# Attention loops in another order, and value products of a tile's two batches issued in turn

## The edit

The steps of both attention loops are put in another order. A step now does on TensorE: the transposes of tile n, two to four projections of the group that is needed next, both halves of the value products of tile n, the scores of tile n+1, both halves of the output projection of tile n, and two or three further projections. The output projection of a tile no longer reaches into the next step. The second half of the value products writes the two projection banks (b_proj) instead of b_pv; what it waits for is that the last two projections have been read from these banks. The banks of the self attention projections are made in another order, and ScalarE, VectorE, GpSimd and the DMA queue follow. Within the value products the loop over the batches is now the innermost one: the first term of batch 0, the first term of batch 1, the second term of batch 0, and so on. The number of matmuls and their shapes stay. Cut to its core:

```diff
-PLAIN_BANKS = (1, 4, 5, 8, 9, 10, 11)
+PLAIN_BANKS = (1, 10, 11, 4, 5, 8, 9)
+BANK_ORDER = (0, 1, 2, 3, 6, 7, 10, 11, 4, 5, 8, 9)
+EVEN_READY, EVEN_NEXT, ODD_READY = (2, 3, 6), (7, 10, 11), (4, 5, 8, 9)
...
+        def value_bank(ph, half, b, t, n):
+
+            if half == 0:
+                return b_pv[b]
+            if ph == SELF and type(n) is int and n == TILES - 1:
+                return b_score[b]
+            return b_proj[1 - b if ph == SELF and t % 2 else b]
+
+        def ready_and_next(it, t):
+
+            ready = it * 2 + t // GT + 1
+            return ready, ready + t % 2
...
-            return b_proj[(j + (1 if ph == SELF else 0)) % 2]
+            return b_proj[j % 2 if ph == CROSS else (BANK_ORDER.index(j) + 1) % 2]
...
             def transpose_probs(ph, n, t):
                 s = att[ph]
                 pe.wait_ge(s["probs"], 2 * n + 2)
-                need(pe, s["u_hi"], 4 * n)
-                need(pe, s["u_lo"], 4 * n)
+                used = 4 * n - 2 if type(n) is not int or n > 0 else 0
+                need(pe, s["u_hi"], used)
+                need(pe, s["u_lo"], used)
...
-            def prob_v(ph, n, t, half):
+            def prob_v(ph, n, t, half, ready=None):
                 s = att[ph]
                 if half == 0:
                     pe.wait_ge(s["pT_hi"], 2 * n + 2)
@@ -768,21 +766,25 @@
                     else:
                         pe.wait_ge(s["v_lo"], n + 1)
                         wait_read(pe, n_group(n, t), KPAIR + NPAIR + t % GT)
+                if half == 1 and ph == SELF and type(n) is int and n == TILES - 1:
+                    pe.wait_ge(s["shifted"], 2 * TILES)
                 for b in range(2):
-                    if half == 1:
-                        pe.wait_ge(s["u_hi"], 4 * n + b + 1)
-                        pe.wait_ge(s["u_lo"], 4 * n + b + 1)
-                    rows = slice(b * S, (b + 1) * S)
-                    if ph == CROSS:
-                        last = mm3(b_pv[b][:], lambda l: V[rows, t, l, 0:DV],
-                                   lambda l: PT[rows, l, half * 512:(half + 1) * 512], first=True, final=True)
-                    else:
-                        for a in range(2):
-                            c, kv = half * 512 + a * 256, half * 2 + a
-                            last = mm3(b_pv[b][:, a * 256:(a + 1) * 256],
-                                       lambda l: V[rows, t, l, kv * HD:(kv + 1) * HD],
-                                       lambda l: PT[rows, l, c:c + 256], first=True, final=True)
-                    last.then_inc(s["pv_ps"], 1)
+                    if half == 1 and is_there(ready, GROUPS):
+                        if ph == CROSS:
+                            pe.wait_ge(s["proj_ev"], PROJ[ph] * ready + (7 if t % 2 else 3) + b)
+                        else:
+                            wait_read(pe, ready, (ODD_READY if t % 2 else EVEN_READY)[b - 2])
+                width = 512 if ph == CROSS else 256
+                for a in range(512 // width):
+                    c = half * 512 + a * width
+                    dims = slice(0, DV) if ph == CROSS else slice((half * 2 + a) * HD, (half * 2 + a + 1) * HD)
+                    for i, (v, p) in enumerate(((0, 0), (0, 1), (1, 0))):
+                        for b in range(2):
+                            rows = slice(b * S, (b + 1) * S)
+                            last = mm(value_bank(ph, half, b, t, n)[:, a * width:(a + 1) * width], V[rows, t, v, dims],
+                                      PT[rows, p, c:c + width], start=i == 0, stop=i == 2)
+                            if i == 2 and a == 512 // width - 1:
+                                last.then_inc(s["pv_ps"], 1)
...
-            def step(ph, it, t):
-                n = it * STEPS + t
-                gs = it * 2
-                group_of[t] = gs + t // GT
+            def cross_step(it, t):
+                ph, n = CROSS, it * STEPS + t
+                group_of[t] = it * 2 + t // GT
+                ready, next_ = ready_and_next(it, t)
                 transpose_probs(ph, n, t)
-                final = ph == SELF and type(n) is int and n == TILES - 1
+                if t % 2 == 0 and is_there(ready, GROUPS):
+                    slot = (t // GT + 1) % 2
+                    uses_of[slot] = (it + (t // GT + 1) // 2) * 16 + 16
+                    transpose_ctx(ready, slot)
+                if is_there(ready, GROUPS):
+                    for j in ((6, 7) if t % 2 else (2, 3)):
+                        project_pair(ph, ready, j)
+                prob_v(ph, n, t, 0)
+                prob_v(ph, n, t, 1, ready)
+                if t % 2 and is_there(next_, GROUPS):
+                    transpose_rows(ph, next_)
+                if is_there(n + 1, TILES):
+                    scores(ph, n + 1, it * 2 + (t + 1) // GT, (t + 1) % STEPS)
+                project_out(ph, n, 0)
+                project_out(ph, n, 1)
+                if is_there(next_, GROUPS):
+                    if t % 2:
+                        rows_are_there(ph, next_)
+                    for j in ((0, 1) if t % 2 else (4, 5)):
+                        project_pair(ph, next_, j)
+
+            def self_step(it, t):
+                ph, n = SELF, it * STEPS + t
+                group_of[t] = it * 2 + t // GT
+                ready, next_ = ready_and_next(it, t)
+                final = type(n) is int and n == TILES - 1
+                transpose_probs(ph, n, t)
                 if final:
                     transpose_chunk(0)
-                ahead = gs + (t // GT + 2 if t % 2 else t // GT + 1)
-                if t % 2:
-                    if is_there(ahead, GROUPS):
-                        transpose_rows(ph, ahead)
-                elif ph == CROSS and is_there(ahead, GROUPS):
-                    slot = (t // GT + 1) % 2
-                    uses_of[slot] = (it + (t // GT + 1) // 2) * 16 + 16
-                    transpose_ctx(ahead, slot)
+                if is_there(ready, GROUPS):
+                    if t % 2:
+                        spread_factors(ready)
+                    project_banks(ready, ODD_READY if t % 2 else EVEN_READY)
+                prob_v(ph, n, t, 0)
+                prob_v(ph, n, t, 1, ready)
+                if t % 2 == 0 and is_there(ready, GROUPS):
+                    square_sums(ready)
+                if t % 2 and is_there(next_, GROUPS):
+                    transpose_rows(ph, next_)
                 if is_there(n + 1, TILES):
-                    scores(ph, n + 1, gs + (t + 1) // GT, (t + 1) % STEPS)
-                if is_there(ahead, GROUPS):
-                    (first_work if t % 2 else second_work)(ph, ahead)
-                prob_v(ph, n, t, 0)
-                if ph == SELF and t % 2 == 0 and is_there(ahead, GROUPS):
-                    spread_factors(ahead)
-                if type(n) is not int or n > 0:
-                    project_out(ph, n - 1, 1)
-                prob_v(ph, n, t, 1)
+                    scores(ph, n + 1, it * 2 + (t + 1) // GT, (t + 1) % STEPS)
+                if is_first(n):
+                    pe.wait_ge(pr["hi_s"], 8)
+                    pe.wait_ge(pr["lo_wo"], WO_PIECES)
                 project_out(ph, n, 0)
                 if final:
                     pe.wait_ge(pr["rt_w"], 1)
                     router(0, 0)
-                if ph == SELF and t % 2 and is_there(ahead, GROUPS):
-                    square_sums(ahead)
-
-            def attention(ph):
-                transpose_rows(ph, 0)
-                if ph == CROSS:
-                    transpose_ctx(0, 0)
-                first_work(ph, 0)
-                if ph == SELF:
-                    square_sums(0)
-                second_work(ph, 0)
-                transpose_rows(ph, 1)
-                if ph == CROSS:
-                    scores(ph, 0, 0, 0)
-                    first_work(ph, 1)
-                else:
-                    pe.wait_ge(att[SELF]["hT_hi"], 2)
-                    pe.wait_ge(att[SELF]["hT_lo"], 2)
-                    first_keys(1)
-                    scores(ph, 0, 0, 0)
-                    first_queries(1)
-                    square_sums(1)
-                    pe.wait_ge(pr["hi_s"], 8)
-                    pe.wait_ge(pr["lo_wo"], WO_PIECES)
+                project_out(ph, n, 1)
+                if is_there(next_, GROUPS):
+                    if t % 2:
+                        first_keys(next_)
+                    else:
+                        project_banks(next_, EVEN_NEXT)
...
-            def u_high(ph, n, half):
+            def u_high(ph, n, half, t=None):
                 s = att[ph]
                 for b in range(2):
                     act.wait_ge(s["pv_ps"], 4 * n + 2 * half + b + 1)
                     copy(U[:, half, 0, :, b * S:(b + 1) * S],
-                         b_pv[b][:].rearrange("p (h c) -> p h c", h=NPAIR)).then_inc(s["u_hi"], 1)
+                         value_bank(ph, half, b, t, n)[:].rearrange("p (h c) -> p h c", h=NPAIR)).then_inc(s["u_hi"], 1)
```

(187 more changed lines are left out.)

311 lines of the change are left out of this document (87 added, 224 removed).

## What the kernel has to compute

```
x = x + cross(layernorm(x), ctx)          # 16 heads of 128, 8 kv heads, context rows of 128
x = x + block(layernorm(x))

def cross(h, c):                          # weights Wq, Wk, Wv, Wo
    q, k, v = h @ Wq, c @ Wk, c @ Wv
    a = softmax(mask(q k^T / sqrt(128)))  # 64 x 64 per batch and head
    return (a v) @ Wo

def block(x):
    h = rmsnorm(x, ln1_w)
    q, k, v = rmsnorm(h @ wq), rmsnorm(h @ wk), h @ wv     # 16 heads, 4 kv heads
    q, k = rope(q), rope(k)                                # first 64 dimensions of a head
    x1 = x + (softmax(causal(q k^T / sqrt(128))) v) @ wo
    h2 = rmsnorm(x1, ln2_w)
    # 8 experts, the two best per row, silu(h2 wg) * (h2 wu), then wd
    return x1 + experts(h2)
```

## The kernel as it stood

| what | before |
| --- | --- |
| time, median of 3 runs | 1767.64 us (1766.38 to 1769.42) |
| the profiled execution: time, span | 1766.91 us, 1765.1 us |
| TensorE matmuls busy (PE) | 1696.6 us, 96% of the span, 12005 matmuls |
| TensorE weight loads busy (PEld) | 1532.1 us, 87% |
| VectorE (DVE), ScalarE (ACT), GpSimd (POOL) busy | 1271.7, 791.1, 645.0 us |
| the cross attention loop, stretch 50 to 400 us | PE busy 344.84 of 350 us |
| the self attention loop, stretch 780 to 1150 us | PE busy 363.87 of 370 us |
| granted TensorE clock in both stretches | 1.00 |
| longest waits of PE, by whom it waited for | keys on DVE 11.5 us in 15 waits; query copies on DVE 6.1 us in 11; U on DVE 4.6 us in 6; row sums on DVE 3.3 us in 16 |

### One profiled run, no edit

One profiled execution on the slowest core, in us unless ns is written; L12 is line 12 of the kernel. 1 busy time (PEld: TensorE's weight loads), 2 busy tenths in 40 slices (PEclk: granted clock), 3 DMA queues, 4 the chain that ended last, 5 costly groups with the idle time before them and its releaser, 6 DMA issues.

```text
span 1765.1 us, 35101 instructions
## 1 busy us (share of the span) xinstructions
PE 1696.6 (96%) x12005; PEld 1532.1 (87%) x12005; DVE 1271.7 (72%) x3002; ACT 791.1 (45%) x1636; POOL 645.0 (37%) x504
## 2 busy tenths in 40 slices
PE   6999999999999997899999999999999999999998
PEld 6898988988988877799999999999999987888887
DVE  4577777767777676677676777777677678877776
ACT  4444444444444443344444444444444454444443
POOL 0111111111111107554445554444455516656655
PEclk8999999999999998999999999999999999999999
DMA  5000100100100041111111111111111141121100
GB/s 173 3 28 28 43 27 27 39 27 27 42 27 31 26 161 31 43 48 40 49 44 40 48 48 37 43 46 39 45 48 48 33 132 34 37 69 40 36 13 24
DMA packets 102445, 80.37 MB, mean 46 GB/s; under 512 B 9696, under 2 KB 100964, under 8 KB 101860
## 3 DMA queue, kind: packets, MB, share of 16 engines
q1 hardware_dynamic: 102372, 79.42, 15.5%
HBM read 41.64 MB, written 16.78 MB: 33 GB/s over the span
## 4 chain that ended last, share of the span: by engine, by line
PE 85%; DVE 8%; issue 2%; ACT 2%; DMA 1%; POOL 1%; SPq 1%; DVEq 0%; POOLq 0%; ACTq 0%
PE b_proj L516 29%; PE b_out L516 22%; PE b_score L516 17%; PE b_pv L516 11%; PE b_pv L756 3%; PE b_misc L516 2%; ACT prob L1078 1%; PE b_misc L595 1%; DVE keys L1532 1%; DMA xin<-in_x_dram 1%; DVE qT L1718 1%; ACT k_sq L1044 1%; DVE k_sq L1694 0%; DVE weights L1658 0%; DVE summed L1458 0%
## 5 line engine op out<-in xcount | busy, mean ns | idle before, releaser
L516 PE MATMUL b_proj<-hT,weights 128*128 128x256 f32 x3456 | 435.3, 286 | 11.6 <-DVE keys L1532 11.5
L516 PEld LDWEIGHTS b_proj<-hT,weights 128*128 128x128 f32 x3456 | 422.8, 193 | 14.4 <-issue 14.1
L516 PE MATMUL b_out<-weights,U 128*128 128x512 f32 (+1 forms) x2048 | 396.3, 347 | 3.3 <-DVE summed L1459 3.3
L516 PEld LDWEIGHTS b_out<-weights,U 128*128 128x128 f32 x2048 | 314.8, 190 | 75.9 <-issue 16.3
L1781 POOL TENSOR_TENSOR prob<-prob,sm 128x512 f32<-128x512 f32 x128 | 143.2, 1139 | 560.2 <-DVE sm L1429 373.2
L516 PE MATMUL b_score<-keys,qT 128*128 128x64 f32 (+1 forms) x2048 | 237.7, 275 | 0.0
L516 PEld LDWEIGHTS b_score<-keys,qT 128*128 128x128 f32 x2048 | 234.2, 192 | 0.1
L1310 DVE TENSOR_TENSOR U<-b_pv,U 128x512 fp32r<-128x512 f32 x256 | 164.5, 684 | 93.5 <-ACT U L970 93.0
L970 ACT ACTIVATE U<-b_pv 128x512 fp32r<-128x512 f32 x256 | 139.9, 596 | 146.0 <-PE b_pv L516 145.1
L970 ACT ACTIVATE qT<-b_proj,norm_w 128x256 f32<-128x256 f32 x256 | 107.0, 470 | 134.6 <-PE b_proj L516 134.6
L516 PE MATMUL b_pv<-PT,V 64*128 64x256 f32 (+1 forms) x1152 | 154.7, 339 | 7.3 <-DVE U L1310 4.6
(11 more groups left out here) (168 smaller groups left out, 2365.6 us busy)
## 6 DMA issues: line engine op xcount, KB each, us to landing
mask_rot<-qT SPq DMA_DIRECT2D x256, 64.0 KB, 2.0
xin<-in_x_dram SPq DMA_DIRECT2D x16, 256.0 KB, 2.8
res<-in_x_dram SPq DMA_DIRECT2D x16, 256.0 KB, 2.9
x_scratch<-summed SPq DMA_DIRECT2D x32, 128.0 KB, 1.9
y_scratch<-ln_out SPq DMA_DIRECT2D x32, 128.0 KB, 2.0
xin<-y_scratch SPq DMA_DIRECT2D x16, 256.0 KB, 2.7
res<-y_scratch SPq DMA_DIRECT2D x16, 256.0 KB, 2.8
mask_rot<-keys SPq DMA_DIRECT2D x64, 64.0 KB, 2.0
```

Source lines behind the costliest of these rows:

```text
L516: return nc.tensor.matmul(dst, lhsT, rhs, start=start, stop=stop, skip_group_check=True)
```

## On the chip

The kernel now needs 3.0% more time.

The changed kernel takes 1818.67 us (median of 4 runs, 1816.63 to 1830.4) against 1767.44 us of the kernel before: ratio 1.030, 95% interval 1.0262 to 1.0339. It is 51 us slower, where 34 us faster was forecast.

A forecast was written before the change was run, and what follows sets the result against it. The prediction took TensorE to bound both attention loops, so the end moves by what its own work shrinks: 1767.6 - 22 (cross) - 16 (self) + 3 (new order) = about 1733 us, range 1705 to 1762.

The forecast's parts named there:

- Both loops are bound by TensorE: Both attention loops: matmuls busy 344.84 of 350 us in cross, 363.87 of 370 us in self attention, at full clock.
- The matmuls of two batches run side by side: Value products: batches use different rows and banks; in turn, about 0.8 us a half in cross, 1.0 us in self attention.
- This saves 22 us in cross and 16 us in self attention: Value products in turn: 0.7 us x 32 tiles in cross attention, 0.25 us x 64 halves in self attention.
- The term of 22 us: Cross attention value products: 0.15 and 0.7 us saved a tile, less about 0.15 us waiting, 0.7 us x 32 tiles.
- The new order costs 3 us: Both loops: fewer of the 11.5 us of key waits, a few us more at loop ends; net small loss, 3 us.
- The strongest way to the other side: Both loops: late softmax chain makes TensorE wait 0.8 us a tile, 51 us against 38 saved, 1781 us; slower given 0.12.

The follow-up runs named there:

- both mended: The changed kernel with GpSimd's rotation of the fourth bank held until the factors are done and, in cross attention alone, output-row sums after the next tile's low probabilities: 1755.36 us.

## Looking back

### Why the prediction was wrong

The prediction was 1733 us, the measured time 1818.67 us beside 1767.44 us before: the wrong way.

**The main cause** is the new order of the steps: it makes TensorE wait for VectorE. TensorE's busy time fell from 1696.6 to 1678.3 us, its idle time rose from 68.5 to 139.9 us. The order alone, without the turns, took 1809.3 us. The largest part is in self attention, where VectorE's chain of small operations for the norm factors now runs beside GpSimd's rotations and takes 6.8 us in most groups of two tiles instead of 4.2 us; in most groups TensorE waits 1.4 us for it, and another 1.4 us for the low part of V that VectorE makes behind it. When GpSimd's rotation was held back until the factors were done, the chain took 4.8 us and the kernel 1770.16 us, 48 us less. The second part is in cross attention, where VectorE sums and norms the output rows of a tile before it makes the low part of the next tile's probabilities, and TensorE waits 1.2 to 1.5 us in every second tile and 4.5 and 4.7 us in the last two. With that mended as well the kernel took 1755.36 us. The third part, 24 to 30 us in two profiles, is what stayed then at the ends of the loops, in the passage between them and behind them.

Point by point:

- **Both loops are bound by TensorE.** By its busy share (98% there) they were, but the other engines' chains lay just behind. With the turns alone put into the kernel before, the value products took 27.7 us less, and the kernel 5 us less (1762.69 us beside 1767.88): TensorE's waits for the copies of U (the value products' results) and for the output sums grew from 7.9 to 27.2 us. The prediction carried every us that TensorE saved to the end.
- **The matmuls of two batches run side by side, 0.8 us for a half in cross attention and 1.0 us in self attention.** Right: 0.77 to 0.91 and, but for a few, 0.9 to 1.0 us.
- **This saves 22 us in cross and 16 us in self attention.** The halves in self attention went from 81.4 to 63.0 us, 18 us. In cross attention they went from 66.1 to 55.9 us, 10 us. The term of 22 us was mis-sized, with 10 us measured, because I took one second half of 1.53 us as typical: 47 of the 64 halves before already took 0.97 us, since both banks were free when they began and the matmuls of batch 1 overlapped those of batch 0 without being issued in turn. Nor did the turns give those 10 us: with the new order alone, batch 0 first, cross attention's halves add up to 55.8 us. What helped was that the second half has banks of its own.
- **The new order costs 3 us.** This is the step that failed. I counted what the order did to TensorE's cover and not what it put ahead of what on VectorE, GpSimd and the DMA queue. The new order alone made the kernel 41 us slower (1809.3 us), although the value products were 17 us shorter in it than before.
- **The strongest way to the other side**, that the softmax chain comes late behind VectorE's in-order work and costs 0.8 us a tile, 1781 us, had the right engine and the wrong place. The probabilities come in time (PE waited 5.0 us for GpSimd's normalisation, in 2 waits); late are their low parts and the factors. And it left out what an idle stretch costs behind it: where TensorE had idled 2.82 and 0.40 us in a group, the granted clock then was 0.50 for three us, and 48 projection matmuls took 7.50 us, against 6.0 us in groups without it. That happened in 6 of 13 groups of the changed kernel between 780 and 1400 us, in five of them after two waits of 1.4 to 1.5 us, while other groups with the same two waits kept the clock; with GpSimd held it happened in none. Behind the wait of 4.54 us at the end of cross attention 32 score matmuls took 7.09 us instead of 3.79.

The granted clock after such a wait, in the changed kernel (stretch and its length, then busy us and instructions of PE, PEld, DVE, ACT, POOL, the granted clock, DMA):

```profile
906.00:910.00 4.00, 1.01 (x6) 0.82 (x7) 3.61 (x11) 0.51 (x2) 1.29 (x1) 1.00 0.08 18
910.00:913.00 3.00, 3.00 (x16) 3.00 (x15) 2.97 (x7) 0.54 (x2) 0.03 (x1) 0.50 0.13 44
913.00:917.00 4.00, 4.00 (x34) 4.00 (x32) 2.18 (x2) 1.97 (x5) 1.27 (x1) 0.95 0.20 66
```

0.50 is the lower of TensorE's two levels, 1.2 instead of 2.4 GHz. The Trainium skill, "TensorE: Matmul & The Clock Gate", section "What's actually happening", says that the clock is granted by recent activity and has these two levels; the rows agree.

The loop of self attention was 5 us longer with both mended than with GpSimd held alone (674.0 beside 668.6 us). The waits for the low part of V account for it: 14.7 beside 9.0 us between 780 and 1400 us, since one of VectorE's two norms of rows in front of it ran beside a GpSimd rotation and took 1.4 us instead of 0.35 in 13 of 13 groups instead of 8.

What stays open is how the 24 to 30 us at the loop ends divide between missing cover and order. At self attention's tile 30, with a wait of 5.9 us, both act: VectorE computes the first statistics for the experts ahead of the low part of the probabilities, and the scores that stood between transposes and value products have gone behind them. The lower clock behind the waits at the loop ends differs from one execution to the next (the last two tiles of cross attention took 38.3 us in one profile and 33.4 us in another of kernels with the same cross attention, and 35.2 and 28.9 us in two others), so the figures for the ends are good to some 6 us.

### What to carry to other kernels

Before reordering a kernel whose busiest engine is at 96%, write down for each thing this engine waits for what stands ahead of it in the other engines' and the DMA queue's own order, because a saving on the busiest engine ends where the next chain begins (28 us saved gave 5). Look also at what will newly run at the same time on VectorE and GpSimd: a chain of short VectorE operations belongs where GpSimd is idle, and one wait that kept GpSimd off it was worth 48 us. Check a sum's typical duration against all its instances, not against one row.

### What the runs showed of the hardware

- A VectorE operation on 2 columns (SCALAR_TENSOR_TENSOR, both inputs in SBUF) took 160 ns when GpSimd was idle, and 1.22 us when a GpSimd operation began just before it: all 12 instances of that line between 780 and 1400 us in the kernel before took 160 to 163 ns, all 13 in the changed kernel 1215 to 1224 ns, and all 13 with GpSimd held 160 to 163 ns. The Trainium skill, "SBUF — State Buffer", section "Who interferes with whom", states that a VectorE instruction with two SBUF inputs contends with a GpSimd instruction that reads SBUF, that one with at most one SBUF input doesn't unless it runs in a 2-port mode, which tensor_scalar can enter, and that in those modes the first to issue blocks the other for its whole instruction. The trace agrees: besides those with two inputs (TENSOR_TENSOR, SCALAR_TENSOR_TENSOR) TENSOR_SCALARs stretch that start inside a GpSimd operation. In the changed kernel one on 128x256 took 1.35 to 1.36 us in 12 cases and 0.34 to 0.35 us alone, and one on 128x128 1.29 us instead of 0.28 to 0.29. The one at 903.74, with 0.17 us, began just before GpSimd's at 903.76. Operations that read one input from PSUM did not stretch: the low part of the probabilities took 0.68 us in all 20 cases in which it started inside a GpSimd operation.
- fp32r matmuls with 64 contracted rows, of batches on different partitions, overlap by themselves: six of 512 columns took 0.97 us with batch 0 issued first, and 0.96 to 0.98 us in turn. Twelve of 256 columns gained more from turns: 1.32 us against 0.98 us. In turn twelve took 0.91 to 1.00 us to the next group, 76 to 83 ns each, beside 1.25 us with batch 0 first, so the pair did not reach twice the speed.
- After a wait of 1.97 us of TensorE at the end of cross attention the granted clock fell to 0.50 in one profile and stayed at 1.00 in another: 32 score matmuls took 7.09 us in the one and 3.79 us in the other.
